# Placing the split of the first output weights in a two-layer fused kernel

**Profile.** How to read it: one execution, slowest core, us unless ns; L and a number is a source line. 1 busy time by engine, 2 the same in 40 slices (tenths; PEclk the granted TensorE clock), 3 DMA queues, 4 the chain that set the end, 5 groups by cost and what they waited for, 6 DMA issues and landing times.

```text
span 210.7 us, 4507 instructions; the slowest of 8 cores (209.3 to 210.7 us)
## 1 busy us (share of the span) xinstructions
PE 199.4 (95%) x1487; PEld 184.2 (87%) x1487; DVE 153.7 (73%) x397; ACT 129.8 (62%) x323; POOL 143.6 (68%) x164
## 2 busy tenths in 40 slices
PE   7799989999999999999999999999996999999994
PEld 6497679999888898898999999998795789999993
DVE  1786987966657399664989999995486767488744
ACT  2446877778897730557667776678653459565640
POOL 3107799798795799895979787766642663677641
PEclk9789999999999999999999999999999999999999
DMA  5992469909900699802999999463440005000001
GB/s 89 279 312 78 144 233 215 329 18 299 325 28 2 167 194 219 308 26 37 177 316 327 310 267 314 160 162 140 149 149 0 3 0 149 5 2 3 2 0 50
DMA packets 15047, 31.54 MB, mean 150 GB/s; under 512 B 2304, under 2 KB 7728, under 8 KB 14896
## 3 DMA queue, kind: packets, MB, share of 16 engines
q1 hardware_dynamic: 15024, 31.25, 50.3%
HBM read 30.94 MB, written 0.30 MB: 148 GB/s over the span
## 4 chain that ended last, share of the span: by engine, by line
PE 75%; DVE 10%; POOL 7%; issue 2%; ACT 2%; DMA 2%; DVEq 0%; SPq 0%; POOLq 0%; ACTq 0%
PE bank L122 17%; PE bank L124 16%; PE bank L123 16%; POOL c_pairs L1171 4%; PE bank L677 2%; PE bank L674 2%; PE bank L675 2%; DMA x<-in_x 2%; PE bank L384 2%; PE bank L1722 2%; DVE a_rc L992 2%; DVE a_rs L993 2%; PE bank L386 1%; PE bank L385 1%; PE bank L1927 1%
## 5 line engine op out<-in xcount | busy, mean ns | idle before, releaser
L138 POOL TENSOR_TENSOR f_h_l<-f_h,f_h_h 128x256 fp32r<-128x256 f32 x39 | 32.6, 836 | 24.2 <-ACT f_h_h L134 24.2
L122 PE MATMUL bank<-f_xT_h,in_h 128*128 128x256 f32 (+1 forms) x164 | 46.3, 283 | 0.0
L124 PE MATMUL bank<-f_xT_h,in_l 128*128 128x256 f32 (+1 forms) x164 | 46.1, 281 | 0.0
L123 PE MATMUL bank<-f_xT_l,in_h 128*128 128x256 f32 (+1 forms) x164 | 46.0, 281 | 0.0
L138 POOL TENSOR_TENSOR in_l<-in_raw,in_h 128x512 fp32r<-128x512 f32 x26 | 34.6, 1331 | 2.5 <-ACT in_h L134 1.6
L134 ACT ACTIVATE in_h<-in_raw 128x1024 fp32r<-128x1024 f32 x21 | 22.2, 1058 | 16.4 <-PE bank L124 16.3
L122 PEld LDWEIGHTS bank<-f_xT_h,in_h 128*128 128x128 f32 (+1 forms) x164 | 30.8, 188 | 0.0
L123 PEld LDWEIGHTS bank<-f_xT_l,in_h 128*128 128x128 f32 (+1 forms) x164 | 30.8, 188 | 0.0
L124 PEld LDWEIGHTS bank<-f_xT_h,in_l 128*128 128x128 f32 (+1 forms) x164 | 30.7, 187 | 0.0
L122 PE MATMUL bank<-out_h,f_h_h 128*128 128x256 f32 (+1 forms) x82 | 23.9, 292 | 0.8 <-issue 0.4
L138 DVE TENSOR_TENSOR out_l<-out_raw,out_h 128x512 fp32r<-128x512 f32 x16 | 24.1, 1508 | 0.2
(11 more groups left out here) (232 smaller groups left out, 576.4 us busy)
## 6 DMA issues: line engine op xcount, KB each, us to landing
in_raw<-in_L_in SPq DMA_DIRECT2D x21, 512.0 KB, 6.4
out_raw<-in_L_out SPq DMA_DIRECT2D x21, 256.0 KB, 6.7
a_w_raw<-in_L_attn_in SPq DMA_DIRECT2D x3, 768.0 KB, 6.6
a_wo_raw<-in_L_attn_out SPq DMA_DIRECT2D x4, 512.0 KB, 5.2
taps_sb<-in_taps SPq DMA_DIRECT2D x1, 2048.0 KB, 11.7
f_spread<-weight_rows SPq DMA_DIRECT2D x4, 512.0 KB, 11.1
taps_sb<-delayed SPq DMA_DIRECT2D x1, 1408.0 KB, 13.3
a_w_raw<-in_L_attn_in SPq DMA_DIRECT2D x3, 256.0 KB, 5.3
```

Of the source, the lines that this page charges most:

```text
L122: pe.matmul(out, lh, rh, start=start, stop=False, **more)
L123: pe.matmul(out, lh, rl, start=False, stop=False, **more)
L124: return pe.matmul(out, ll, rh, start=False, stop=stop, **more)
L138: return eng.tensor_tensor(dst, src, hi.bitcast(F32), ALU.subtract)
```

**Timings so far.**

| what | value |
| --- | --- |
| time, median of 3 | 212.65 us |
| time of the profiled execution | 212.53 us |
| its span on the slowest core (core 7) | 210.7 us |
| spans of the 8 cores | 209.3 to 210.7 us |
| PE busy | 199.4 us (95%) |
| DVE busy | 153.7 us (73%) |
| ACT busy | 129.8 us (62%) |
| POOL busy | 143.6 us (68%) |
| granted clock, die medians | 1.000 and 0.999 |

**Computes.**

```python
q = (x @ Wq).reshape(B, S, 16, 128).transpose(0, 2, 1, 3)
k = (x @ Wk).reshape(B, S, 4, 128).transpose(0, 2, 1, 3)
v = (x @ Wv).reshape(B, S, 4, 128).transpose(0, 2, 1, 3)
q, k = rotated_and_scaled(q), rotated_and_scaled(k)          # rope with xpos scale
scores = jnp.einsum('bhqd,bhkd->bhqk', q, k) / scale         # k, v repeated 4 times
attn = jax.nn.softmax(jnp.where(causal, scores, -jnp.inf), axis=-1)
out = jnp.einsum('bhqk,bhkd->bhqd', attn, v).transpose(0, 2, 1, 3).reshape(B, S, 16 * 128)
x = x + out @ Wo
...   # a long convolution, experts, then attention, convolution and experts of layer 1
```

**Modification.** ScalarE rounds the first piece of the output weights ahead of unit 0's exponentials, where before it did so behind them and behind the copies of unit 1. VectorE makes its low part directly behind unit 0's row maxima, where before it came behind the reciprocals of unit 0 and the taking of unit 2's projections. No operation is added or removed.

```diff
@@ def scalar: the loop over m @@
                 copy_qk(m + 1)
             if m == 1:
                 ahead.add_skip(act)
+            if m == 0:
+                split_out(0)
             exps(m)
             if m < M - 2:
                 copy_qk(m + 1)
@@
                 ring.split_out_hi(act, 0)
             if 1 <= m < M - 2:
                 output_hi(m - 1)
-            if m == 0:
-                split_out(0)
             if m in (0, 2):
                 split_q(m // 2 + 2)
                 split_kv(m // 2 + 2)
```

**Effect.** The edit hardly moved the run time (-0.47%).

| | before | after |
| --- | --- | --- |
| time, median of 22 runs each | 212.91 us | 211.94 us |
| ratio, 95% interval | | 0.9953 (0.9934 to 0.9972) |
| time of the profiled execution | 212.53 us | 212.25 us |
| its slowest core's span | 210.7 us (core 7) | 210.4 us (core 1) |
| spans of the 8 cores | 209.3 to 210.7 us | 208.8 to 210.4 us |

The kernel became faster by 0.47%, which is 1.0 us of 212.91, with an interval of 0.6 to 1.4 us.

The account below looks back on a forecast made before the run. From 18 to 28 us a chain through VectorE and GpSimd was taken to bound the kernel by setting the start of TensorE's full run; 212.65 - 0.86 = 211.8 us, range 211.2 to 212.6 us.

Parts of the forecast that it names:

- Both operations fit into idle time: Before unit 0's exponentials and reciprocals: ScalarE's 2.04 us wait takes the 1.1 us rounding, VectorE's 1.58 us the 1.13 to 1.21 us subtraction.
- The way to the other side: Subtraction at 18.1 us stops GpSimd's unit 2 weight low part for 1.1 us, or output weights land late: 213.3 us.
- The gain is GpSimd's, 0.86 us: GpSimd's addition for unit 2 falls from 2.43 to 1.57 us, so unit 1's normalised probabilities reach TensorE 0.86 us earlier.
- The second hold stays, only earlier: VectorE's own weight subtraction still holds up GpSimd's 2.25 us low part of the key and value weights, only earlier.
- VectorE's 1.1 us does not all count: VectorE reaches unit 1's row maxima 1.1 us sooner, but GpSimd is the later input to TensorE's start.
- TensorE carries the gain to the end: TensorE, almost without a gap from 28.40 to about 46 us, carries the 0.86 us earlier start forward.
- The earlier load of the next output piece is worth nothing: The next output piece is loaded some 4 us sooner, but TensorE does not wait for it.
- The forecast time: Whole kernel: 212.65 - 0.86 = 211.8 us, between 211.2 and 212.6 us; chance 0.98 for within 2%.

**Why the prediction was right, and what it left out.**

The main cause of the 1.0 us (0.6 to 1.4) is that VectorE's 1.13 us subtraction of the output weights left the stretch that leads to TensorE's saturated run, where it cost twice: it stood in VectorE's own path, and, both its inputs being in SBUF, it held up GpSimd's addition, which took 2.43 us beside it and 1.57 us without it. TensorE's start, counted from that addition, came 0.85 us earlier on all 8 cores. With ScalarE's move alone the kernel took 212.47 us, the time of the kernel before, which took 212.27 us beside it (ratio 1.0004, 0.9985 to 1.0024).

- **Both operations fit into idle time.** Forecast from waits of 2.04 and 1.58 us; after, 0.84 and 0.50 us of them were left on the slowest core, and GpSimd's addition for unit 2 began as long after unit 0's first row maximum as before (5.09 to 5.20 us against 5.08 to 5.19). Right. It was a condition, not a detail: with VectorE's operation moved and ScalarE's not, the kernel took 215.12 us, 1.4% more than before, in part by a fall of TensorE's clock.
- **The way to the other side.** The moved subtraction was named as what could stop GpSimd early, which would delay unit 2. On five of the 8 cores it did stop it: the small value subtraction ahead of unit 0's normalising took 1.44 us instead of 0.46 us. It cost nothing, because GpSimd then still waited for VectorE's reciprocals, but of that wait only 0.29 us were left, a margin that the forecast had not worked out.
- **The gain is GpSimd's, 0.86 us.** The forecast was that GpSimd's path is the later of the two inputs and would gain the 0.86 us by which its addition was held up. Measured 0.85 us, from the addition's start to TensorE's transposes, in every core. A further VectorE subtraction put back in the old place gave back the 2.43 us of the addition, the 6.11 us from its start to the transposes, and the time of the kernel before. The Trainium skill's page "SBUF — State Buffer", section "SBUF: two separate sides", has VectorE with two SBUF inputs and a GpSimd operation that reads SBUF contend for one pair of ports, whichever starts first keeping it for its whole instruction. The traces agree, in both directions: VectorE's subtraction held GpSimd up for 0.86 us, and VectorE's own weight subtraction took 1.78 us where it began beside one of GpSimd and 1.21 us where GpSimd stood idle; with one input in PSUM the addition beside it took 1.57 us.
- **The second hold stays, only earlier.** Right: GpSimd's low part of the key and value weights fell from 2.25 to 1.28 us, but its value subtraction rose from 0.45 to 1.44 us.
- **VectorE's 1.1 us does not all count.** Right: a GpSimd operation of 0.57 us added to the changed kernel moved the transposes by 0.57 us, so GpSimd leads. But how much of it counts was not worked out. The projection behind the transposes also needs VectorE's rotation of unit 3, and before the change VectorE's path was only about 0.3 us ahead of GpSimd's (an estimate from the traces: 6.23 us against 6.52 us after the start of GpSimd's addition). So 0.3 of the 0.85 us could come from GpSimd's path alone, and the rest needed VectorE's saved time too. With 1.28 us of VectorE work put back that reads PSUM, and so does not hold the addition up, the projection started 6.43 us after the start of GpSimd's addition, against 6.52 us before and 5.67 us with the change, and the kernel took 212.29 us (ratio 1.0010, 0.9974 to 1.0046). My expectation of 0.5 us for that run failed, because it did not foresee that VectorE's weight subtraction would then wait for GpSimd: it took 1.78 us instead of 1.31 us, and the projection came 0.41 us later than expected.
- **TensorE carries the gain to the end.** Right: from the transposes to the end it is 182.2 to 182.4 us before and 182.2 to 182.7 us after.
- **The earlier load of the next output piece is worth nothing.** Right: with the load early and the VectorE operation put back, the time was that of before (ratio 1.0012, 0.9981 to 1.0043).
- **The forecast time**, 211.8 us, was a subtraction from a median of 212.65 us; the median of 22 runs of the kernel before is 212.91 us, of the changed one 211.94 us. From 212.91 us the same subtraction gives 212.05 us. The traces show 0.85 us of the measured 1.0 us; the rest lies within the interval and I do not explain it.

**What to carry to other kernels.**

Where VectorE works on two SBUF tensors in a stretch in which GpSimd has the later path, count the operation twice, once for each engine, and look for an idle place for it before that stretch; GpSimd's same operation at two lengths (2.43 and 1.57 us here) is the sign of it in a timeline. Then check the second path before promising the gain: two engines' paths that lie closer together than the promised gain (0.3 us against 0.85 us here) must both be shortened. If the moved operation depends on another engine, that engine's part must move too.

**What the hardware showed that I had not expected.**

The hold is mutual, and it is for whole operations. VectorE's 128x1024 weight subtraction, with both inputs in SBUF, took 1.46 us before, 1.31 us after, 1.78 us with the added VectorE work from PSUM and 1.92 us with the added GpSimd operation. In all four it ended 1.07 to 1.09 us behind the end of the GpSimd operation that it had found at work (after the change: GpSimd's addition ends at 22.43 + 1.57 = 24.00 us, VectorE's subtraction at 23.77 + 1.31 = 25.08 us). An operation of the same shape that began while GpSimd stood idle, at 15.50 us in the changed kernel, took 1.21 us.

With VectorE's operation moved and ScalarE's not, TensorE waited 2.45 us in the stretch before its full load. This was followed by a fall of the granted clock from 1.00 to 0.65 and 0.78 in the next two stretches of 3 us, on core 0, means of stretches that lie between the levels of 2.4 GHz (1.00) and 1.2 GHz (0.50); core 6 had the same wait of 2.45 us and kept 1.00. The mean clock of the whole span was 0.984 to 0.992 on the other seven cores. In all four executions of this kernel two cores kept 1.000, with spans of 211.2 and 211.4 us; the other 30 had 0.983 to 0.992 and 211.9 to 213.9 us. The Trainium skill's page "TensorE: Matmul & The Clock Gate", section "What's actually happening", has the clock gated by how busy TensorE has lately been; that the same wait lowers it on one core and not on another agrees with its remark that the observation is free-running and does not restart with the kernel. The fall added about 1.1 us on core 0 (from the start of GpSimd's addition to the transposes 6.40 us, against 5.26 us on core 6).
